# Seven of twelve products of an encoder step as three float32r passes over high and low parts, with new queue orders

## The diff under test

Seven products of a chunk (q, k, v and the four of the first feed-forward matrix) are no longer one float32 product each. The moving operand and the weights are split into a high part, rounded to float32r, and a low part, the remainder, and three float32r passes are added up in the bank: high by high, high by low, low by high. VectorE makes the high parts of the chunk (`high_xb`, `high_x1`), GpSimd the low parts (`low_xb`, `low_x1`), and VectorE splits the weights once in a block (`split_weights`). The other five products (o, and the second feed-forward matrix) and the transposes stay float32. The pipeline is two stages deeper, `x1` has four buffers in place of three, the PSUM banks are shared out differently, and the operations of every queue stand in another order. The two table loads per step stay. Some semaphores are merged into one that counts several steps of a chain, which leaves the work as it is.

```diff
-    LAST_STAGE = 5
+    LAST_STAGE = 7
...
-        ps_q, ps_k, ps_v, ps_o = banks[2], banks[5], banks[3], banks[7]
-        ps_y1t, ps_z1t, ps_y2t, ps_z2t = banks[1], banks[6], banks[3], banks[7]
-        ps_h, ps_f = (banks[4], banks[2], banks[6], banks[5]), banks[0]
+        ps_q, ps_k, ps_v, ps_o = banks[7], banks[5], banks[0], banks[3]
+        ps_y1t, ps_z1t, ps_y2t, ps_z2t = banks[6], banks[2], banks[2], banks[1]
+        ps_h, ps_f = (banks[3], banks[4], banks[5], banks[1]), banks[4]
...
-        x1, h = sb("x1", [P, 3, CH]), sb("h", [P, 2, 4, CH])
+        x1, h = sb("x1", [P, 4, CH]), sb("h", [P, 2, 4, CH])
+        xb_high, xb_low, x1_high, x1_low = (sb(k, [P, 2, CH], F32R) for k in ("xb_high", "xb_low", "x1_high", "x1_low"))
+        wa_high, wa_low = sb("wa_high", [P, 2, 3 * D], F32R), sb("wa_low", [P, 2, 3 * D], F32R)
+        w1_high, w1_low = sb("w1_high", [P, 2, FF], F32R), sb("w1_low", [P, 2, FF], F32R)
...
+            def product(out, w_high, w_low, n, k, high, low):
+
+                slot, cols = (n // NCH) % 2, slice(k * P, (k + 1) * P)
+                nc.tensor.matmul(out, w_high[:, slot, cols], high[:, n % 2, :], start=True, stop=False)
+                nc.tensor.matmul(out, w_high[:, slot, cols], low[:, n % 2, :], start=False, stop=False)
+                return nc.tensor.matmul(out, w_low[:, slot, cols], high[:, n % 2, :], start=False, stop=True)
+
             def project_q(n):
-                freed(pe, (act_h[1], n - 4), (dve_q, n - 1))
-                nc.tensor.matmul(ps_q[:], weights_a(n)[:, 0:D], XB[:, chunk(n)], start=True, stop=True).then_inc(pe_q, 1)
+                done(pe, dve_q, n - 1)
+                product(ps_q[:], wa_high, wa_low, n, 0, xb_high, xb_low).then_inc(pe_q, 1)
...
             def hidden(n, j):
-                done(pe, act_x1, n)
+                done(pe, pool_x1l, n)
                 if j == 0:
-                    done(pe, act_h[0], n - 1)
+                    freed(pe, (act_g1, n + 2), (act_h[0], n - 1))
                 elif j == 1:
-                    freed(pe, (dve_q, n + 3), (act_h[1], n - 1))
+                    freed(pe, (act_g2, n - 1), (act_h[1], n - 1))
                 elif j == 2:
-                    freed(pe, (act_x1, n), (act_h[2], n - 1))
+                    freed(pe, (dve_k, n + 4), (act_h[2], n - 1))
                 elif j == 3:
-                    freed(pe, (dve_k, n + 3), (act_h[3], n - 1))
-                nc.tensor.matmul(ps_h[j][:], weights_b(n)[:, D + j * P:D + (j + 1) * P], x1[:, n % 3, :],
-                                 start=True, stop=True).then_inc(pe_h[j], 1)
+                    freed(pe, (act_xb, n - 2), (act_h[3], n - 1))
+                product(ps_h[j][:], w1_high, w1_low, n, j, x1_high, x1_low).then_inc(pe_h[j], 1)
...
             def step(s):
+                at(feed_forward, s - 6, 3)
                 at(tokens_1, s - 3)
-                at(project_v, s - 1)
+                at(features_2, s - 7)
+                at(features_1, s - 4)
+                at(hidden, s - 5, 0)
+                at(hidden, s - 5, 2)
+                at(hidden, s - 5, 1)
+                at(hidden, s - 5, 3)
+                at(project_o, s - 2)
+                at(tokens_2, s - 6)
+                at(feed_forward, s - 5, 0)
+                at(project_k, s)
+                at(feed_forward, s - 5, 1)
+                at(project_q, s)
                 at(feed_forward, s - 5, 2)
-                at(hidden, s - 4, 2)
-                at(feed_forward, s - 5, 3)
-                at(hidden, s - 4, 0)
-                at(project_o, s - 2)
-                at(hidden, s - 4, 3)
-                at(tokens_2, s - 5)
-                at(hidden, s - 4, 1)
-                at(feed_forward, s - 4, 0)
-                at(project_k, s)
-                at(project_q, s)
-                at(features_1, s - 3)
-                at(feed_forward, s - 4, 1)
-                at(features_2, s - 5)
+                at(project_v, s)
...
             def step(s):
-                at(gelu_2, s - 5)
-                at(gelu_h, s - 4, 2)
-                at(gelu_h, s - 4, 0)
-                at(gelu_1, s - 2)
-                at(gelu_h, s - 4, 3)
-                at(gelu_h, s - 4, 1)
-                nc.scalar.preload_act_table_set("natural_log_exp_and_others")
                 at(negative_k, s)
                 at(log_den, s - 1)
-                at(scale_1, s - 3)
+                at(exp_k, s)
                 at(deltas, s - 1)
-                at(scale_2, s - 5)
-                at(exp_k, s)
                 at(exp_q, s)
                 nc.scalar.preload_act_table(ACT.Gelu_apprx_tanh)
+                at(scale_2, s - 6)
+                at(gelu_2, s - 5)
+                at(gelu_h, s - 4, 0)
+                at(scale_1, s - 3)
+                at(gelu_h, s - 4, 1)
+                at(gelu_h, s - 4, 2)
+                at(gelu_h, s - 4, 3)
+                at(gelu_1, s - 1)
+                nc.scalar.preload_act_table_set("natural_log_exp_and_others")
...
+            def low_xb(n):
+                done(pool, dve_xh, n)
+                done(pool, pe_v, n - 2)
+                nc.gpsimd.tensor_tensor(xb_low[:, n % 2, :], XB[:, chunk(n)], xb_high[:, n % 2, :].bitcast(F32), ALU.subtract).then_inc(pool_xl, 1)
+
+            def low_x1(n):
+                done(pool, dve_x1h, n)
+                done(pool, pe_h[3], n - 2)
+                nc.gpsimd.tensor_tensor(x1_low[:, n % 2, :], x1[:, n % 4, :], x1_high[:, n % 2, :].bitcast(F32), ALU.subtract).then_inc(pool_x1l, 1)
...
             def step(s):
-                at(power_2, s - 5)
-                at(values, s - 1)
-                at(less_one, s)
-                at(power_1, s - 2)
-                at(residual_2, s - 4)
-                at(add_one, s)
-                at(key_sums, s)
-                at(residual_1, s - 1)
+                at(less_one, s - 2)
+                at(residual_2, s - 7)
+                at(power_1, s - 4)
+                at(key_sums, s - 2)
+                at(add_one, s - 2)
+                at(residual_1, s - 3)
+                at(power_2, s - 7)
+                at(low_x1, s - 5)
+                at(low_xb, s)
+                at(values, s - 2)
...
+            def split_weights(blk):
+                slot, one = blk % 2, slice(blk % 2, blk % 2 + 1)
...
+                w_1 = wb[:, slot, D:D + FF]
+                nc.vector.tensor_copy(wa_high[:, slot, :], wa[:, slot, 0:3 * D])
+                nc.vector.tensor_copy(w1_high[:, slot, :], w_1).then_inc(dve_split, 1)
+                dve.wait_ge(dve_split, 2 * blk + 1)
+                nc.vector.tensor_tensor(wa_low[:, slot, :], wa[:, slot, 0:3 * D], wa_high[:, slot, :].bitcast(F32), ALU.subtract)
+                nc.vector.tensor_tensor(w1_low[:, slot, :], w_1, w1_high[:, slot, :].bitcast(F32), ALU.subtract)
...
+            def high_xb(n):
...
+                nc.vector.tensor_copy(xb_high[:, n % 2, :], XB[:, chunk(n)]).then_inc(dve_xh, 1)
+
+            def high_x1(n):
+                done(dve, act_x1, n)
+                done(dve, pe_h[3], n - 2)
+                nc.vector.tensor_copy(x1_high[:, n % 2, :], x1[:, n % 4, :]).then_inc(dve_x1h, 1)
...
             def step(s):
-                at(normal_1, s - 3)
-                at(stats_2, s - 5)
-                at(inverse_sum, s - 1)
-                at(negative_factor, s - 1)
-                at(normal_2, s - 5)
-                at(clamp_q, s)
-                at(stats_1, s - 2)
-                at(feature_k, s)
-                at(elu_q, s)
-                at(sums, s)
+                at(elu_q, s - 2)
+                at(high_xb, s)
+                at(normal_1, s - 4)
+                at(stats_2, s - 7)
+                at(high_x1, s - 5)
+                at(clamp_q, s - 1)
+                at(inverse_sum, s - 2)
+                at(negative_factor, s - 2)
+                at(normal_2, s - 7)
+                at(feature_k, s - 1)
+                at(stats_1, s - 3)
+                at(sums, s - 1)
```

More of the change, by code:

```diff
@@ L1114, in run_l1_blocks @@
         pe_h = [sem(f"pe_h{j}") for j in range(4)]
-        act_eq, act_rk, act_ek, act_ln, act_dl, act_x1, act_g1, act_g2, act_xb = (sem(k) for k in (
-            "act_eq", "act_rk", "act_ek", "act_ln", "act_dl", "act_x1", "act_g1", "act_g2", "act_xb"))
+        act_eq, act_ek, act_ln, act_dl, act_x1, act_g1, act_g2, act_xb = (sem(k) for k in (
+            "act_eq", "act_ek", "act_ln", "act_dl", "act_x1", "act_g1", "act_g2", "act_xb"))
         act_h = [sem(f"act_h{j}") for j in range(4)]
[L1118 to L1123, removed]
+        dve_split, dve_xh, dve_x1h, dve_tq, dve_q, dve_k, dve_v, dve_kvr = (sem(k) for k in (
+            "dve_split", "dve_xh", "dve_x1h", "dve_tq", "dve_q", "dve_k", "dve_v", "dve_kvr"))
+        dve_st1, dve_z1, dve_st2, dve_z2 = (sem(k) for k in (
+            "dve_st1", "dve_z1", "dve_st2", "dve_z2"))
+        pool_xl, pool_x1l, pool_eq, pool_q1, pool_ks, pool_vt, pool_y1, pool_y2, pool_r1, pool_r2 = (sem(k) for k in (
```

(97 more changed lines are left out.)

6 lines of the change are left out of this document (3 added, 3 removed).

## What the kernel has to compute

```python
for i in range(NUM_BLOCKS):            # 8
    residual = x
    Q = fmap(x @ Wq[i] + bq[i])        # fmap = elu + 1
    K = fmap(x @ Wk[i] + bk[i])
    value = x @ Wv[i] + bv[i]
    KV = jnp.einsum('nsh,nsh->nh', K, value)
    Ksum = jnp.sum(K, axis=1)
    Z = 1.0 / (Q * Ksum[:, None, :] + EPS_ATTN)
    V = Q * KV[:, None, :] * Z
    attn_out = gelu(V @ Wo[i] + bo[i])
    x = _ln(attn_out + residual, ln1_s[i], ln1_b[i])
    residual = x
    h = gelu(x @ W1[i] + b1[i])        # 128 -> 512
    ff_out = gelu(h @ W2[i] + b2[i])   # 512 -> 128
    x = _ln(ff_out + residual, ln2_s[i], ln2_b[i])
```

## Baseline

| what | value |
|---|---|
| median of the timed runs | 3471.65 us |
| profiled execution, its own time | 3466.27 us |
| span of the profiled execution | 3464.1 us |
| granted TensorE clock, mean of the span | 0.899 |
| block stage, first q/k/v product starts | 1763.6 to 3275.0 us |
| TensorE matmul busy in the span | 2834.2 us (82%) |
| VectorE / ScalarE / GpSimd busy in the span | 2033.5 / 2098.0 / 1251.8 us |

### Its profile

How to read it: one execution, slowest core, us unless ns; L and a number is a source line. 1 busy time by engine, 2 the same in 40 slices (tenths; PEclk the granted TensorE clock), 3 DMA queues, 4 the chain that set the end, 5 groups by cost and what they waited for, 6 DMA issues and landing times. The chain is left out here.

```text
span 3464.1 us, 53587 instructions
## 1 busy us (share of the span) xinstructions
PE 2834.2 (82%) x15920; PEld 1595.7 (46%) x15920; DVE 2033.5 (59%) x7279; ACT 2098.0 (61%) x3467; POOL 1251.8 (36%) x1684
## 2 busy tenths in 40 slices
PE   5799999999720499951279999999999999999954
PEld 4455555555610255530235555555555555555522
DVE  5566666666530133322467777777777777777744
ACT  2377677677100122210178888888888888888832
POOL 1000000000247200037545555555555555555521
PEclk9799999999555799975589999999999999999975
DMA  3300000000011233321000000000000000000000
GB/s 117 131 1 0 0 0 0 0 0 1 0 42 52 98 116 126 123 69 53 23 19 1 10 1 3 8 3 8 3 8 1 10 1 3 8 1 1 1 13 36
DMA packets 39331, 94.32 MB, mean 27 GB/s; under 512 B 7898, under 2 KB 9840, under 8 KB 38896
## 3 DMA queue, kind: packets, MB, share of 16 engines
q1 hardware_dynamic: 25344, 65.24, 5.5%
q0 software_dynamic: 8192, 16.79, 1.6%
q10 hardware_dynamic: 5616, 10.23, 0.8%
HBM read 59.19 MB, written 33.03 MB: 27 GB/s over the span
## 5 line engine op out<-in xcount | busy, mean ns | idle before, releaser
L1231 PE MATMUL blk_bank<-h,wb 128*128 128x512 f32 x1024 | 523.3, 593 | 0.0
L1224 PE MATMUL blk_bank<-x,wb 128*128 128x512 f32 x1024 | 523.0, 593 | 0.0
L86 DVE TENSOR_SCALAR z<-blk_bank,blk_mv,blk_rstd 128x128 f32<-128x128 f32 x1024 | 349.6, 404 | 111.4 <-POOL blk_rstd L1385 109.2
L1312 ACT ACTIVATE h<-blk_bank,wb 128x512 f32<-128x512 f32 x512 | 336.6, 686 | 98.1 <-PE blk_bank L1224 98.1
L692 ACT ACTIVATE probs<-ps_ks 128x768 f32<-128x768 f32 x256 | 207.8, 812 | 198.8 <-PE ps_ks L551 198.1
L743 DVE TENSOR_REDUCE mx<-ps_qs 128x4 f32<-128x768 f32 x256 | 244.7, 956 | 103.7 <-PE ps_qs L551 93.7
L1048 DVE TENSOR_TENSOR ex_hid<-ex_ps,ex_act_s 128x512 f32<-128x512 f32 (+1 forms) x117 | 80.7, 690 | 342.1 <-PE ex_ps L981 342.1
L1224 PEld LDWEIGHTS blk_bank<-x,wb 128*128 128x128 f32 x1024 | 184.9, 191 | 184.2 <-issue 183.5
L717 POOL COPY v_aug<-v_all 128x256 f32 (+1 forms) x32 | 12.8, 403 | 709.8 <-PE ps_pv L594 698.1
L1231 PEld LDWEIGHTS blk_bank<-h,wb 128*128 128x128 f32 x1024 | 184.7, 191 | 182.1 <-issue 180.8
L965 POOL DMA_INDIRECT ex_back<-rows_out,ex_place x128 | 120.9, 945 | 403.4 <-DMA rows_out<-ex_y_rows 362.9
(11 more groups left out here) (216 smaller groups left out, 7169.2 us busy)
## 6 DMA issues: line engine op xcount, KB each, us to landing
ex_w<-in_w_exp SPq DMA_DIRECT2D x39, 544.0 KB, 3.7
ex_x_rows<-rows_in SPq DMA_DIRECT2D x39, 256.0 KB, 3.9
rows_out<-ex_y_rows ACTq DMA_DIRECT2D x39, 256.0 KB, 2.0
rows_in<-zeros SPq DMA_DIRECT2D x19, 512.0 KB, 5.1
wb<-in_wb SPq DMA_DIRECT2D x8, 581.0 KB, 3.8
x_in<-in_x SPq DMA_DIRECT2D x16, 256.0 KB, 2.8
X<-in_x SPq DMA_DIRECT2D x16, 256.0 KB, 2.9
out<-n_out SPq DMA_DIRECT2D x16, 256.0 KB, 2.0
```

The lines of the kernel that those rows point to most:

```text
L86: ins = nc.vector.tensor_scalar(z[:, s], ps[:, s], ln.mv[:, k, 0:1], ln.rstd[:, k:k + 1], ALU.subtract, ALU.mult)
L1224: nc.tensor.matmul(ps_h[j][:], weights_b(n)[:, D + j * P:D + (j + 1) * P], x1[:, n % 3, :], start=True, stop=True).then_inc(pe_h[j], 1)
L1231: mm = nc.tensor.matmul(ps_f[:], weights_b(n)[:, D + FF + j * P:D + FF + (j + 1) * P], h[:, n % 2, j, :], start=(j == 0), stop=(j == 3))
L1312: nc.scalar.activation(h[:, n % 2, j, :], ps_h[j][:], ACT.Gelu_apprx_tanh, bias=bias_b(n, 3 + j)).then_inc(act_h[j], 1)
```

## Forecast, written ahead of the run

The prediction took TensorE to bound the block stage, with ScalarE level after the change: 3471.65 us, less 161 us for 128 steps 1.26 us shorter, plus 25 us for ends and weight splits, gives 3336 us, range 3285 to 3405.

## Measured

Faster: a run takes 3.2% less time than it did.

The changed kernel takes 3361.22 us (median of four runs, 3358.95 to 3363.24) against 3470.81 us for the kernel before: a ratio of 0.9683 with a 95% interval of 0.9666 to 0.9700, 110 us faster. The profiled execution has a span of 3361.1 us against 3464.1 us, 103 us less.

The account below looks back on a forecast made before the run.

Parts of the forecast that it names:

- TensorE sets the pace of the block stage: Block stage: TensorE, busy in all 700.00 us of the window, sets the step of 12.06 us before the change.
- seven products shrink from 0.86 us to three passes of 0.21 to 0.24 us: TensorE, each step: 6.02 us of float32 products become 4.5 to 5.0 us of float32r passes.
- The work of the other engines in a step: Block-stage step after the change: ScalarE 10.7 us, VectorE 9.8, GpSimd 9.6; they must fit below TensorE's step.
- 10.8 us a step: Block stage: expected length of a step after the change, down from 12.06 us.
- 10.5 to 11.1 us for TensorE: Block stage: TensorE's own step once the seven products are made of three passes each.
- ScalarE's 10.7 us as the place where gain would end: Block-stage step: ScalarE gets no new work, but is level with TensorE, so some of the gain should end there.
- my 0.64 to 0.72 us: TensorE: time that the three float32r passes of one product of 512 columns need.
- 1.26 us a step: Block stage: expected saving in each step, which over 128 chunks is 161 us.
- the 136 us of the forecast: Whole kernel: expected net gain, 161 us saved in the steps less 25 us given back.
- 25 us for the deeper pipeline and the splits: Ends and other blocks: about 20 us for two more stages and the first weight split, a few for later splits.
- The rival with slower as its outcome: Block stage: over 1.3 us more waiting a step, lower clock, slower float32 products; 12.2 us a step, 3515 us; chance 0.05.

## Afterwards

### Why the prediction was right within its range, and what set the time

In this part a step is the time for one chunk of 512 tokens in the middle of the block stage, read from one XB activation (which writes a chunk's result) to the next.

**What the prediction had right.** It said that TensorE sets the pace of the block stage, that seven products shrink from 0.86 us to three passes of 0.21 to 0.24 us, and that the kernel becomes faster by about 135 us, to 3336 us (3285 to 3405). Measured are 3361.22 us, 110 us faster (ratio 0.9683, interval 0.9666 to 0.9700). The work of the other engines in a step came out as it said: ScalarE 10.5, VectorE 9.8 and GpSimd 9.7 us for its 10.7, 9.8 and 9.6. The shorter products are the main cause. With the same new orders and banks, but float32 products, the kernel took 3471.28 us (ratio to before 1.0008, interval 0.9998 to 1.0017), and its step stayed at 12.05 us; with the passes the step is 11.06 us. From the first XB to the last this is 124.8 us less, 9.0 us of which the new orders give with float32 products too, and lose again ahead of the first XB (14.3 us later).

The Trainium skill, "FP8 and Floating Point Precision", section "TensorE Precision Notes", says that a true float32 product makes four passes through the array. The trace agrees roughly: 0.86 us for a float32 product is 3.7 intervals of 0.23 us, so that one pass in four is saved, and not quite a quarter of the time.

**The term that was mis-sized: 10.8 us a step.** I took 10.5 to 11.1 us for TensorE and expected the step near its middle, with ScalarE's 10.7 us as the place where gain would end. Two things came otherwise: the passes are near the dear end of my estimate, and something that the prediction did not count holds the step above TensorE's work. The three passes take 0.70 us, the upper part of my 0.64 to 0.72 us, so TensorE's own work is 7 x 0.70 + 5 x 0.86 + 4 x 0.43 = 10.92 us. A run confirms it: with VectorE's small factor kvr left out, TensorE was busy without a break and the step was 10.90 us. The other 0.16 us of the measured 11.06 us are not TensorE's. In total I had put 1.26 us a step where 1.00 us came, 33 us too much over 128 steps. The two profiled runs differ by 103 us, 33 us less than the 136 us of the forecast; the medians differ by 110 us, 7 us more, which leaves the miss of 25 us. That 11.06 us still lies inside 10.5 to 11.1 us is partly luck: the interval was made for TensorE's work alone, and the 0.16 us were not in it.

**What holds the step above TensorE's work.** It is a ring through all four engines, and GpSimd's subtraction holds up VectorE in it. The timeline of the changed kernel shows one turn (start and duration in us, engine, line, operation, tiles; in brackets the engine's idle time before it and what ended that). XB and g are activations on ScalarE; y, blk_rstd and x_low are a residual addition, a power and the subtraction that makes the low part of x1, on GpSimd; z is a layer norm's normalisation on VectorE, blk_stats, blk_mv and blk_var its statistics, x_high the cast that makes the high part of x1, t_q the clamp of q and kvr a small factor of the attention:

```profile
2600.10 0.78 ACT L1330 ACTIVATE XB<-blk_bank,wb 128x512 f32<-128x512 f32 x1 [0.44 <-PE blk_bank L64]
2600.78 0.68 ACT L1326 ACTIVATE g<-blk_bank,wb 128x512 f32<-128x512 f32 x1
2601.54 1.29 POOL L1396 TENSOR_TENSOR y<-g,x 128x512 f32<-128x512 f32 x1 [0.74 <-ACT g L1326]
2602.80 1.01 POOL L1400 TENSOR_TENSOR blk_rstd<-blk_var,neg_half 128x4 f32<-128x4 f32 x1
2603.85 1.37 DVE L86 TENSOR_SCALAR z<-blk_bank,blk_mv,blk_rstd 128x128 f32<-128x128 f32 x4 [0.47 <-POOL blk_rstd L1400]
2605.13 0.88 DVE L1512 BATCH_NORM_STATS2 blk_stats<-blk_bank 128x6 f32<-128x128 f32 x4
2606.05 0.38 DVE L1516 BATCH_NORM_AGGREGATE blk_mv<-blk_stats 128x2 f32<-128x6 f32 x4
2606.46 0.17 DVE L1519 TENSOR_SCALAR blk_var<-blk_mv 128x4 f32<-128x4 f32 x1
2606.54 0.43 DVE L1449 CAST x_high<-x 128x512 fp32r<-128x512 f32 x1
2606.71 1.14 POOL L1404 TENSOR_TENSOR blk_rstd<-blk_var,neg_half 128x4 f32<-128x4 f32 x1 [0.28 <-DVE blk_var L1519]
2607.74 0.75 DVE L1454 TENSOR_SCALAR t_q<-blk_bank,wa 128x512 f32<-128x512 f32 x1 [0.77 <-PE blk_bank L1190]
2607.83 1.28 POOL L1361 TENSOR_TENSOR x_low<-x,x_high 128x512 fp32r<-128x512 f32 x1
2608.59 0.53 DVE L1488 SCALAR_TENSOR_TENSOR kvr<-kvsum,ks_inv 128x2 f32<-128x2 f32 x1
2609.05 1.35 DVE L86 TENSOR_SCALAR z<-blk_bank,blk_mv,blk_rstd 128x128 f32<-128x128 f32 x4
...
2610.46 1.09 PE L64 MATMUL blk_bank<-ident,z 128*128 128x128 f32 x8
...
2611.15 0.78 ACT L1330 ACTIVATE XB<-blk_bank,wb 128x512 f32<-128x512 f32 x1 [0.44 <-PE blk_bank L64]
```

Read it from XB to XB: XB, g, y, the first blk_rstd, z, the statistics, the second blk_rstd, x_low, kvr, z, the transposes, XB. Each member starts when the one before it in the ring is done, and the turn takes 2611.15 - 2600.10 = 11.05 us. One link is no dependence of the program: x_low on GpSimd and the factor kvr on VectorE have nothing to do with each other. But kvr, two elements a partition, ends at 2609.12, when x_low ends (2609.11); and only with that does the normalisation z behind it in VectorE's queue start (2609.05, its first 0.07 us beside kvr's last), though the power that it needs had been ready since 2607.85. The t_q row, with its 0.77 us of waiting for TensorE's q product, looks like a part of the ring and is none: with q's third pass left out t_q's wait shrank from about 0.76 to 0.53 us, kvr's median duration grew from 533 to 771 ns, and the step stayed at 11.06 us (3357.34 us). But q decides when VectorE reaches kvr. Where that is before x_low begins, kvr is not held up: with a pass taken from all seven products t_q did not wait for q, kvr's median duration was 160 ns, and the step 10.59 us.

The Trainium skill, "SBUF — State Buffer", section "Who interferes with whom", says that a VectorE instruction with two SBUF inputs contends with a GpSimd instruction that reads SBUF, and that the later one waits for the whole of the other. The trace agrees for kvr, which reads two SBUF tensors: it ended within 0.01 us of x_low here. By the same section a VectorE cast can hold up GpSimd. The trace fits that too: the 4-element power that starts while x_high's cast runs (2606.54 to 2606.97) takes 1.14 us, the other one in the step 1.01 us. These 0.13 us are in the ring too, and no run took them away.

**Theories that fell.** That TensorE's work alone sets the changed step: with a pass fewer in v the step stayed at 11.05 us, and the ratio to the kernel before (0.9684 against 0.9683) and the time from the first XB to the last (1398.7 us in both) did not move, where 30 us were due. That the step goes through q: see above. What confirms the ring is the pair of runs without kvr: the step fell to 10.90 us (3334.67 us), TensorE's floor, and from then on v's pass counted, with a step of 10.68 us and 3311.59 us. So the ring with its hold-up costs the change about 22 us of its possible gain (1398.7 against 1376.7 us from the first XB to the last). ScalarE, which I had named as the place where gain would end, stands lower still: with a pass taken from all seven products the step stopped at 10.59 us (3305.70 us) with ScalarE busy 99% of the time.

**What the new orders are for.** With the passes put into the old orders the kernel took 3402.38 us (ratio 0.9811, interval 0.9794 to 0.9827) with a step of 11.38 us. So about 66 us come from the passes even in the old orders, and 41 to 44 us more (by the times, by the ratios) from the orders, which give nothing while the products are long. Whether another placement of the splits in the old orders would do better was not tried.

**The ends.** I gave back 25 us for the deeper pipeline and the splits. The trace shows 19.5 us until the first XB and 2.3 us behind the last: 3.4 us of the 19.5 us had already arisen ahead of the block stage; 6.0 us are a longer wait for the first product (1769.44 - 1760.99 from the issue of the first load, against 1760.06 - 1757.56 before), in which both weights must land and be split; the other 10.1 us are the fill itself. The splits in the seven later blocks cost 0.58 us each, 4 us in all. Together that is 26 us for my 25, so this term was about right. What each of the two causes of the longer fill is worth, the deeper pipeline and the low clock at its start (told at the end), no run separates.

**The rival with slower as its outcome** said that the orders would add over 1.3 us of waiting to every step and that TensorE's pauses would bring down its clock. The step is 0.16 us above TensorE's work, and TensorE is busy for 99.8% of the window at a granted clock of 1.00. Even in the old orders with the passes, where the step is 0.46 us above TensorE's work, the granted clock of the window stayed at 1.00.

### What to carry to other kernels

When the bounding engine is relieved by 9%, ask not only whether the next engines' busy times fit, but which ring of dependences closes one step, and count in it the instructions that merely stand in front in an engine's queue. A tiny VectorE operation that takes several times its usual time and ends together with a GpSimd operation is held up by it. Here it ran undisturbed where it began before the subtraction did (160 ns), and moving it by one place made things worse (by 32 us). Whether a form with fewer SBUF inputs would escape was not tried, and blk_var, which reads one SBUF tensor, was held up too. To learn what one more cut on the busiest engine is worth, take away one small piece of its work: a busy share of 99.8% did not mean that TensorE set the step.

### What the runs showed of the hardware that I had not expected

- A float32r pass of 512 columns starts 0.23 us after the one before, and three passes take 0.70 us against 0.86 us of a float32 product: three passes in place of one product save 19%.
- With VectorE's kvr moved one place later, this operation on two elements a partition took 1.19 us (0.16 us undisturbed) and blk_var, one on four elements, 0.92 us (0.17 us undisturbed) while a GpSimd operation of 128x512 ran; they ended within 0.03 us of it. The profile shows no wait, only the longer duration.
- At the start of the block stage of the changed kernel, after TensorE had stood still for 9.76 us, the passes started 0.43 us apart, nearly twice 0.23 us. The granted clock was 0.50 there, the lower level of 1.2 GHz; the passes came 0.23 us apart again from about 1785 us on. In the kernel before, TensorE had stood still for 3.80 us, and its float32 products came 0.86 us apart from about 1766 us on. So the slow start lasted 15 us in the changed kernel and 6 us in the kernel before. The rows are the first passes, then the busy time by window (columns as above: PE, PEld, DVE, ACT, POOL, clock):

```profile
1769.44 0.76 PE L1188 MATMUL blk_bank<-xb_high,wa_high 128*128 128x512 f32 x1 [9.76 <-POOL xb_low L1356]
1770.00 0.63 PE L1189 MATMUL blk_bank<-xb_low,wa_high 128*128 128x512 f32 x1
1770.43 0.63 PE L1190 MATMUL blk_bank<-xb_high,wa_low 128*128 128x512 f32 x1
...
1769.00:1784.00 15.00, 12.05 (x24) 7.55 (x25) 7.31 (x24) 11.28 (x15) 7.64 (x14) 0.50 0.00 0
```
